# A cross-attention kernel of one core: P and V transposed by VectorE blocks and quadrant transfers instead of TensorE

**Profile.** One profiled execution on the slowest core, in us unless ns is written; L12 is line 12 of the kernel. 1 busy time (PEld: TensorE's weight loads), 2 busy tenths in 40 slices (PEclk: granted clock), 3 DMA queues, 4 the chain that ended last, 5 costly groups with the idle time before them and its releaser, 6 DMA issues.

```text
span 619.9 us, 9238 instructions
## 1 busy us (share of the span) xinstructions
PE 602.0 (97%) x3019; PEld 501.2 (81%) x3019; DVE 435.0 (70%) x902; ACT 285.7 (46%) x526; POOL 1.4 (0%) x6
## 2 busy tenths in 40 slices
PE   6989999999999999999999999999999999999977
PEld 4668888888888888888888888888888888888755
DVE  5799578493957839396987748385774838586787
ACT  6646263451626345263736334262634436172652
POOL 0000000000000000000000000000000000000000
PEclk9999999999999999999999999999999999999989
DMA  8855124050411405141562305151230514025250
GB/s 264 317 161 174 49 65 138 0 169 34 158 45 61 143 0 169 35 152 53 185 188 62 111 32 170 34 165 38 71 116 16 169 34 169 34 91 181 69 171 34
DMA packets 35554, 67.04 MB, mean 108 GB/s; under 512 B 4112, under 2 KB 4496, under 8 KB 35280
## 3 DMA queue, kind: packets, MB, share of 16 engines
q1 hardware_dynamic: 35248, 64.73, 32.6%
q0 software_dynamic: 288, 2.10, 0.9%
HBM read 66.28 MB, written 0.52 MB: 108 GB/s over the span
## 4 chain that ended last, share of the span: by engine, by line
PE 91%; DVE 4%; DMA 2%; ACT 1%; SPq 0%; issue 0%; DVEq 0%
PE pa L323 9%; PE pa L322 9%; PE pa L324 9%; PE pk L324 9%; PE pk L322 9%; PE pk L323 9%; PE ps L322 7%; PE ps L324 7%; PE ps L323 7%; PE pa L407 4%; PE py L322 2%; PE py L324 2%; PE py L323 2%; DMA raw<-ctx_u_dram 2%; PE pa L357 2%; PE ps L375 1%
## 5 line engine op out<-in xcount | busy, mean ns | idle before, releaser
L322 PE MATMUL pk<-ctx_hi,wk_lo 128*128 128x512 f32 x256 | 103.4, 404 | 5.5 <-DVE ctx_lo L793 5.5
L891 DVE CUSTOM_DVE_ANT_0 soft<-ps,maskt 128x512 f32<-128x512 f32 x64 | 43.8, 687 | 84.5 <-PE pa L357 74.0
L322 PE MATMUL pa<-ctx_hi,wv_lo 128*128 128x512 f32 x256 | 101.3, 396 | 0.4 <-DVE wv_lo L793 0.4
L324 PE MATMUL pk<-ctx_hi,wk_hi 128*128 128x512 f32 x256 | 101.0, 395 | 0.0
L323 PE MATMUL pk<-ctx_lo,wk_hi 128*128 128x512 f32 x256 | 100.7, 393 | 0.0
L323 PE MATMUL pa<-ctx_lo,wv_hi 128*128 128x512 f32 x256 | 100.3, 392 | 0.0
L324 PE MATMUL pa<-ctx_hi,wv_hi 128*128 128x512 f32 x256 | 100.2, 391 | 0.0
L793 DVE TENSOR_TENSOR w_lo<-raw,w_hi 128x512 fp32r<-128x512 f32 x128 | 79.8, 683 | 0.2
L611 ACT COPY soft<-pa 128x512 f32<-128x512 f32 x32 | 18.7, 584 | 125.8 <-PE pa L324 125.7
L594 ACT CAST w_hi<-raw 128x512 fp32r<-128x512 f32 x128 | 72.8, 623 | 5.6 <-DMA raw<-wq_u_dram 2.9
L322 PEld LDWEIGHTS pk<-ctx_hi,wk_lo 128*128 128x128 f32 x256 | 48.4, 189 | 15.2 <-DVE ctx_lo L793 5.5
(11 more groups left out here) (161 smaller groups left out, 1020.6 us busy)
## 6 DMA issues: line engine op xcount, KB each, us to landing
raw<-wkv_u_dram SPq DMA_DIRECT2D x64, 256.0 KB, 3.5
raw<-wq_u_dram SPq DMA_DIRECT2D x64, 256.0 KB, 3.8
raw<-wo_u_dram SPq DMA_DIRECT2D x64, 256.0 KB, 3.5
raw<-ctx_u_dram SPq DMA_DIRECT2D x32, 256.0 KB, 4.1
raw<-tab_i_dram SPq DMA_DIRECT2D x4, 258.0 KB, 4.5
maskt<-mask_dram SPq DMA_DIRECT2D x4, 256.0 KB, 5.2
ctx_hi<-tab_e_dram POOLq DMA_DIRECT2D x1, 1024.0 KB, 5.1
ctx_lo<-tab_e_dram POOLq DMA_DIRECT2D x1, 1024.0 KB, 6.9
```

What stands on the lines that cost most here:

```text
L322: nc.tensor.matmul(acc, st_lo, mv_hi, start=first, stop=False)
L324: return nc.tensor.matmul(acc, st_hi, mv_hi, start=False, stop=last)
L891: nc.vector.tensor_tensor_reduce(out=blk(soft, i), in0=blk(ps, i % 2), in1=blk(maskt, i % 2), scale=1.0, scalar=LOWEST, op0=ALU.add, op1=A ...
```

**Old kernel.**

| | before |
|---|---|
| time, median of 3 runs | 623.81 us (623.26 to 625.09) |
| span of the profiled execution | 619.9 us |
| PE busy | 602.0 us (97%), 3019 instructions |
| PE weight loads busy | 501.2 us (81%) |
| VectorE (DVE) busy | 435.0 us (70%) |
| ScalarE (ACT) busy | 285.7 us (46%) |
| GpSimd (POOL) busy | 1.4 us |
| chain that ended last | PE 91%, DVE 4%, DMA 2%, ACT 1% |
| DMA | 67.04 MB, mean 108 GB/s, engines 32.6% + 0.9% busy |

**Task.**

```python
# x: (2, 64, 1024); ctx: (2, 1024, 1024); 32 query heads, 8 key/value heads, head size 128
q = rope((layernorm(x) @ wq) heads)          # (2, 32, 64, 128)
k = rope((ctx @ wk) heads)                   # (2, 8, 1024, 128), shared by 4 query heads each
v = (ctx @ wv) heads                         # (2, 8, 1024, 128)
attn = softmax(q @ k.T / sqrt(128) + mask)
x = x + (attn @ v) @ wo
x = x + autocorrelation(layernorm(x))
x = x + lora_experts(layernorm(x))
```

**Change tried.** TensorE no longer transposes P (in steps 0 to 14) or V (in any step). VectorE transposes both in blocks of 32x32 (`nc.vector.transpose`): V straight from PSUM (`v_flip`), P from `soft` after the division by the row sum, into `tp`. A block transpose leaves the 32-partition quadrants in the wrong places, so 16 DMAs (4x4 pairs of quadrants) move them: `exchange_p` on the SyncE queue (64 KB each, into `soft`), `exchange_v` on the GpSimd queue (32 KB each, into half of `vx`). The pieces are read by ScalarE and VectorE with strided views when they split them into hi and lo. ScalarE's copy of raw V is gone.

The order in a step changes: all four scores first (into four different PSUM halves), then both halves of K's projection, Q's or the output's, the first half of V's, and only then the weighing, with the second half of V's projection in its gaps. The output projection of a head comes one step later. Half of each Q or O weight block is loaded early, half late. To make room in SBUF, Q of batch 1 and O of batch 0 are saved to DRAM and brought back, one head at a time, on the GpSimd queue. The last step still turns P on TensorE.

```diff
-        q1 = sb("q1", HKV * G * SQ)
-        o0 = sb("o0", HKV * G * SQ)
+        tp = sb("tp", 2 * SK)
+        vx = sb("vx", 2 * SK)
+        qst, ost = sb("qst", G * SQ), sb("ost", G * SQ)
         q_hi, q_lo = sb("q_hi", G * SQ, F32R), sb("q_lo", G * SQ, F32R)
-        o_hi, o_lo = sb("o_hi", G * T, F32R), sb("o_lo", G * T, F32R)
         xt_hi, xt_lo = sb("xt_hi", CH * T, F32R), sb("xt_lo", CH * T, F32R)
+        o_hi, o_lo = xt_hi[:, 0:G * T], xt_lo[:, 0:G * T]
...
+        def score_bank(i):
+            return (blk(ps, 0), blk(ps, 1), blk(pa, 0), blk(pk, 1))[i]
+        def p_part(i):
+            return soft.rearrange("p (x m i) -> p x m i", x=8, m=8)[:, :, 2 * i:2 * i + 2]
+        def pt_view(t, i):
+            return blk(t, i % 2).rearrange("p (c x i) -> p x c i", c=2, x=8)
+        def v_part(b):
+            return vf.rearrange("p (a m i) -> p m a i", a=4, m=8)[:, 4 * b:4 * b + 4]
+        def chunks_of(t, b):
+            return blk(t, b).rearrange("p (m a i) -> p m a i", m=4, a=4)
...
+            def exchange_p(s):
+                sp.wait_ge(p_tr, 2 * s + 2)
+                for a, c in moves:
+                    sp.dma_start(soft[quad(c), :].rearrange("p (t a f) -> p t a f", t=2, a=4)[:, :, a],
+                                 tp[quad(a), c * UW:(c + 1) * UW].rearrange("p (t f) -> p t f", t=2)
+                                 ).then_inc(p_in, 16)
...
                 load_wv(step, s + 1)
+                exchange_p(s)
                 load_wk(step, s + 2)
-            step = Step(HKV - 2, HKV - 2)
-            load_w(step, wq_u, HKV - 1)
+                load_w_early(step, wq_u, s + 2)
...
+            def exchange_v(m, again=True):
+                pool.wait_ge(vtr, KB * m + KB)
+                if again:
+                    pool.wait_ge(v_l, KB * m)
+                for a, c in moves:
+                    pool.dma_start(vf[quad(c), a * 2 * P:(a + 1) * 2 * P],
+                                   vt[quad(a), c * 2 * P:(c + 1) * 2 * P]).then_inc(v_in, 16)
+            def save_q(m):
+                pool.wait_ge(q_h, 2 * m + 2)
+                pool.dma_start(q_d[m], qst[:, :]).then_inc(q_saved, 16)
+            def save_o(s):
+                pool.wait_ge(o_raw, s + 1)
+                pool.dma_start(o_d[s], ost[:, :]).then_inc(o_saved, 16)
+            def restore_q(m):
+                pool.wait_ge(q_l, m)
+                pool.dma_start(qst[:, :], q_d[m - HKV]).then_inc(q_back, 16)
+            def restore_o(s):
+                pool.wait_ge(o_used, s - HKV)
+                pool.dma_start(ost[:, :], o_d[s - HKV]).then_inc(o_back, 16)
+            save_q(0)
+            exchange_v(0, again=False)
+            for s in range(HKV - 1):
+                save_q(s + 1)
+                save_o(s)
+                exchange_v(s + 1)
...
+            def weigh_and_v(s):
+                weigh(s, 0)
+                weigh(s, 1)
+                v_project(s + 1, 1, chunks=range(0, 4))
+                weigh(s, 2)
+                weigh(s, 3)
+                v_project(s + 1, 1, chunks=range(4, CH))
...
+            def step_0(s, at, first=False):
                 step = Step(s, at)
+                scores(s, None if first else (o_raw, s))
+                k_project(s + 1, 0, step.wk_now(1).count(1))
+                k_project(s + 1, 1)
+                q_project(s + 1, step.w_now)
                 v_project(s + 1, 0, step.wv(1).count(1))
                 q_transposes(s + 1)
+                weigh_and_v(s)
...
+            step, before = Step(s, s), Step(s - 1, s - 1)
+            scores(s, (o_raw, s))
+            k_project(s + 1, 0, step.wk_now(1).count(1), ctx_at=lambda c: before.ctx(c).count(0))
+            v_project(s + 1, 0, step.wv(1).count(1))
+            k_project(s + 1, 1, ctx_at=lambda c: step.ctx(c).count(0))
+            weigh_and_v(s)
+            def step_1(s, at, o_left):
+                step = Step(s, at)
+                scores(s, o_left)
+                k_project(s + 1, 0, step.wk_now(1).count(1))
+                k_project(s + 1, 1)
+                if at > HKV:
+                    out_project(s - 1, step.w_now, final=False)
+                v_project(s + 1, 0, step.wv(1).count(1))
+                if at == STEPS - 2:
+                    v_project(s + 1, 1, chunks=range(0, 4))
+                    weigh(s, 0)
+                    weigh(s, 1)
+                    v_project(s + 1, 1, chunks=range(4, CH))
+                    weigh(s, 2)
+                    weigh(s, 3)
+                else:
+                    weigh_and_v(s)
...
+            s = STEPS - 1
             step = Step(s, s)
+            scores(s, (o_l, s - HKV))
+            out_project(s - 1, step.w_now, final=False, js=range(0, 6))
+            turn(s, 0)
+            turn(s, 1)
+            out_project(s - 1, step.w_now, final=False, js=range(6, W_U))
             for i in range(4):
                 weigh(s, i)
                 if i < 2:
                     turn(s, i + 2)
+            out_project(s, step.w_last, final=True)
...
             def v_his(m, again=True):
+                act.wait_ge(v_in, 256 * m + 256)
+                if again:
+                    act.wait_ge(pv, 4 * m)
                 for b in range(KB):
-                    act.wait_ge(vtr, KB * m + b + 1)
-                    if again:
-                        act.wait_ge(pv, 4 * m)
-                    nc.scalar.copy(blk(v_hi, b), blk(pa, b)).then_inc(v_h, 1)
+                    nc.scalar.copy(chunks_of(v_hi, b), v_part(b)).then_inc(v_h, 1)
...
+            def pt_his(s, quarters, first=False):
+                for i in quarters:
+                    if i == 0:
+                        act.wait_ge(p_in, 256 * s + 256)
                     if i >= 2 or not first:
                         act.wait_ge(pv, 4 * s + i - 1)
+                    nc.scalar.copy(pt_view(pt_hi, i), p_part(i)).then_inc(pt_h, 1)
...
+            def v_flip(m, b):
+                dve.wait_ge(vproj, KB * m + b + 1)
+                nc.vector.transpose(vt.rearrange("p (c m i) -> p m c i", c=4, m=8)[:, 4 * b:4 * b + 4],
+                                    blk(pa, b).rearrange("p (m c i) -> p m c i", m=4, c=4)).then_inc(vtr, 1)
...
+                    if flip:
+                        dve.wait_ge(prob, 2 * s + t + 1)
+                        nc.vector.transpose(tp.rearrange("p (c t m i) -> p t m c i", c=4, t=2, m=8)[:, t],
+                                            blk(soft, t, SK).rearrange("p (m c i) -> p m c i", m=8, c=4)
+                                            ).then_inc(p_tr, 1)
...
+            def step_0(s, at):
                 step = Step(s, at)
+                softmax(s, 0)
                 divide(s)
+                for j in range(W_LATE):
+                    unit(step.w_late(j), w_hi, w_lo, W_LATE + j)
+                rotate(s + 1, 0)
                 for j in range(WV_U):
                     unit(step.wv(j), wv_hi, wv_lo, j)
+                k_lo_next(s + 1, 0)
+                v_los(s)
+                pt_los(s, (0, 1))
+                rotate_q(s + 1)
+                rotate(s + 1, 1)
+                if at == LAST0:
+                    for j in range(WK_U):
+                        unit(step.wk(j), wk_hi, wk_lo, j)
+                k_lo_next(s + 1, 1)
+                q_lo_0(s + 1)
                 pt_los(s, (2, 3))
+                v_flip(s + 1, 0)
+                if at == LAST0:
+                    for j in range(CH):
+                        unit(step.ctx(j), ctx_hi, ctx_lo, j)
+                else:
+                    for j in range(WK_U):
+                        unit(step.wk(j), wk_hi, wk_lo, j)
+                    for j in range(W_LATE):
+                        unit(step.w_early(j), w_hi, w_lo, j)
+                v_flip(s + 1, 1)
```

More of the change, by code:

```diff
@@ L234, in load_wk, with load_w_late, load_w_early @@
                     load_unit(step.wk(i), wkv_u[head, i])
-            def load_w(step, table, head):
-                for j in range(W_U):
-                    load_unit(step.w(j), table[head, j])
+            def load_w_late(step, table, head):
+                for j in range(W_LATE):
+                    load_unit(step.w_late(j), table[head, W_LATE + j])
+            def load_w_early(step, table, head):
+                for j in range(W_LATE):
+                    load_unit(step.w_early(j), table[head, j])
             def load_mask(b):
@@ L258, in _ @@
                 load_pro(FIRST_WK1 + i, wkv_u[1, i])
-            with sp.Fori(0, HKV - 2) as s:
+            for i in range(W_LATE):
+                load_pro(FIRST_WK1 + WK_U + i, wq_u[1, i])
+            with sp.Fori(0, LAST0) as s:
                 step = Step(s, 0)
-                load_w(step, wq_u, s + 1)
+                load_w_late(step, wq_u, s + 1)
                 load_wv(step, s + 1)
+                exchange_p(s)
                 load_wk(step, s + 2)
-            step = Step(HKV - 2, HKV - 2)
-            load_w(step, wq_u, HKV - 1)
+                load_w_early(step, wq_u, s + 2)
```

(255 more changed lines are left out.)

301 lines of the change are left out of this document (127 added, 174 removed).

**Effect.** Run time stayed within half a per cent, up by 0.32%.

The kernel got 0.3% slower: 625.35 us (median of 20 runs, 621.68 to 627.34) against 623.12 us (20 runs, 621.21 to 625.09); ratio 1.0032, 95% interval 1.0018 to 1.0046. The two profiled executions have spans of 625.3 and 619.9 us.

The account below looks back on a forecast made before the run. TensorE, busy 97% of the span, was taken to bound the kernel. 41 us of transposes saved, less waits of 8, 10 and 5 us, gave 18 us gained, from 623.8 to 606 us, range 588 to 630.

Parts of the forecast that it names:

- The transposes cost 0.45 us for four, 41 us in all: On TensorE, 368 of 384 transposes of P and V go: 92 x 0.45 = 41 us, at most, off the path.
- VectorE gets about 3.5 us more a step, and becomes nearly as full as TensorE: On VectorE, about 3.5 us more per step, 28 of some 34 us, assuming 1.1 us per 128x1024 transpose pass.
- 16 issues at 0.46 us, 7.4 us for an exchange of P: Exchange of P: 16 issues at 0.46 us, 7.4 us, and some 2.5 us to land.
- the exchange of V on GpSimd: Exchange of V on GpSimd: 16 issues at about 0.6 us, 9.6 us plus landing.
- 0.6 us of waits in each of 13 normal steps, 8 us: Normal steps: both exchanges end shortly before the weighing, some 24 us in; 0.6 us waits in 13 steps, 8 us.
- The two steps between the batches wait about 5 us each: The two steps between the batches have less work ahead of the weighing and wait about 5 us each.
- The last step waits 5 us for V: Last step: V needed about 9 us in, its exchange takes over 12 us and the split: 5 us wait.
- The prediction had 23 us back: Waits returned: 8 us in 13 normal steps, 10 in the two between the batches, 5 in the last.
- The strongest way to the other side: Exchanges several us longer or block transposes at half speed: VectorE's order 38 us a step, kernel near 645; slower 0.17.

**Why the prediction was wrong.**

The prediction was 606 us (588 to 630), faster at 0.78; the kernel took 625.35 us against 623.12 before.

**The main cause.** At the boundary between the batches (step 7 of 0 to 15) four context loads stand behind the exchange of P, the 16 small DMAs that put the transposed blocks in place, in SyncE's queue. That exchange waits until P is flipped and then takes 10.2 us to issue, so the loads leave 11 to 15 us after VectorE had freed their slots (the splits that free them end between 292 and 298 us, the loads go from 307.0 on). TensorE waits 9.65 us for them in the middle of a projection, then 4.6 us for P's split, which comes after K's rotation on VectorE, and works at half clock for a while after each. The step took 46.5 us where it had taken 30.3. With the loads issued first and nothing else changed, the kernel took 615.8 us: 9.6 us less, enough by itself to turn slower into faster (0.988 of before), and half of the 19 us by which it missed the 606.

**What is behind both that and most of the other waits: the number of issues.** With four of the 16 pieces of P the kernel took 598.8 us; with all 16 issues but an eighth of the bytes it took 622.3. So it is 12 issues more of 0.6 us one after the other in each step, and not the traffic, that cost some 23 of the 26.5 us between 625.3 and 598.8. The 9.6 us above are not on top of these: the same issues are what the loads waited for.

**The sum, term by term.**

- "The transposes cost 0.45 us for four, 41 us in all": right. Steps of batch 0 went from 36.3 to 33.6 us and those of batch 1 from 35.85 to 33.2 where nothing waited, 2.7 us each, six times 0.45.
- "VectorE gets about 3.5 us more a step, and becomes nearly as full as TensorE": right in size (24.8 to 28.2 us in a step of batch 0; the transpose of 128x1024 took 1.25 us where 1.1 was assumed), and without consequence in a normal step: with four pieces of P in place of 16 it held none up. The Trainium skill, in "Vector Engine (DVE) Microarchitecture Reference", section "The reshape front-end and per-opcode configuration", says that a block transpose sustains one element per cycle and lane. The rows agree so far as the time goes with the elements of a row: 1.25 us for 1024 of them, 0.71 us for 512, where a split of 512 took 0.69.
- "16 issues at 0.46 us, 7.4 us for an exchange of P": wrong in size. The price was read from loads of 128 partitions from HBM; a move of 32 partitions from SBUF to SBUF took 0.597 us and 0.64 from one to the next, 10.2 us. For the exchange of V on GpSimd I had 9.6 us; it took 8.7 in step 14.
- "0.6 us of waits in each of 13 normal steps, 8 us": it was 5.1 in step 0, 1.0 in steps 1 to 6 together and 7.1 in steps 9 to 13, 13 us in all, mostly for the split of P that the longer exchange makes late; with four pieces in place of 16 all but 0.1 us of it went.
- "The two steps between the batches wait about 5 us each": **the step that failed.** Step 8 lost 4.6 us, as said. Step 7 lost 18.9 against the 27.6 us that its work takes: 4.6 at the weighing, the kind of wait that the 5 us stood for, and on top of it 9.65 for the context and about 4 by the clock, for which the sum had nothing. I had followed P to the weighing and VectorE's order, but not what the exchange holds up on its own queue: its wait and its 10 us stand ahead of every later load in SyncE's program. In a normal step six loads go ahead of it and what follows is needed a step later; in step 7 what follows is needed at once.
- "The last step waits 5 us for V": too small, and the reason wrong. TensorE waited 0.8 us for V there. Step 14 lost 5.4 us, for weights of the output projection that VectorE must split ahead of O and of the next softmax. The rest lost 2.9, of which about 2.3 is the half clock behind that wait (granted 0.50 over 4.6 us). With O's split moved ahead of the weights the kernel took 626.5 us: the wait of 5.3 us became one of 4.65 us behind the next scores.

Summed: 40.5 us off in steps 0 to 14, and 0.9 + 5.1 + 1.0 + 18.9 + 4.6 + 7.1 + 5.4 + 2.9 = 45.9 us back (0.9 is ahead of step 0): 5.4 us, which is what the two profiled executions differ by. The prediction had 23 us back; of the 23 that it lacked, 13.5 are in the two steps between the batches.

**The strongest way to the other side**, as the prediction had it (exchanges several us longer than thought, VectorE's chain grows to 38 us a step), had the right source, the length of the exchange (10.2 us of issues, not 7.4), but the wrong place: steps 1 to 6 and 9 to 13 took 33.7 to 35.7 us, not 38. Steps 1 to 6 had the slack (1.0 us lost in all), steps 9 to 13 lost 7.1 us, and the large loss came where something else stood in the same queue.

The Trainium skill says in "Perfetto Trace Analysis", section "What 'DMA-bound' means", that when the issuing engine's track is solid with DMA slices the window is descriptor generation and large descriptors are what matter. That the window is not the moving of data agrees with this case: pieces of 64 KB and of 8 KB both took 0.597 us to issue, and the chain of waits has these issues at 21%. That the size of the descriptors is what matters is not borne out: a piece with runs of a row an eighth as long, and one with half as many runs (0.591 us), issued as slowly, and of what was tried only fewer DMAs gained much. The Trainium skill, in "DMA: Bandwidth & Descriptors", section "Issuing engines are not separate DMA queues", has issuing from several engines save only the sequencer's time, "which is usually small relative to the DMA itself"; here one issue of 0.6 us stands against 2.1 us of landing, but sixteen of them take 10.2 us one after the other while the landings overlap, and that time is the one that counts. P's issues were not moved to another engine in these runs, so what that would give was not tried.

**What to carry to other kernels.**

When a change puts a group of DMAs that waits for computed data into a queue that also carries loads, list for every step, the odd ones at boundaries above all, which loads stand behind it and when they are needed: the cost is the wait plus the issues, not the transfer. Price small DMAs by count, from a row of the same kind (partitions, source and destination), and not from a large load. And when TensorE is the full engine, cutting its work pays what the rows say, 2.7 us a step here, as long as each term that could stop it once for long is followed through; here one step lost 18.9 us, nearly half of the 40.5 that the transposes of all steps were worth.

**What the runs showed of the hardware.**

- A DMA of 32 partitions, SBUF to SBUF, takes SyncE's queue 0.60 us (0.64 from start to start), whether it moves 64, 32 or 8 KB and one or two runs of a row. Loads of 128 partitions from HBM (256 KB) took 0.33 us in the same queue. A like piece on GpSimd took 0.50 to 0.53.
- The bytes of the exchange cost little: with 8 KB a piece in place of 64 the kernel took 3 us less, and a piece landed 1.8 us after its issue in place of 2.1, with the DMA engines about half busy.
- A stop of TensorE by 9.65 us was followed by work at half clock (granted 0.61 over 311.4 to 316.3 us, 0.50 over 320.8 to 325), which cost about 4 us by my estimate from these stretches (that stop and the 4.6 us one after it): matmuls of 512 columns came 0.43 us apart in place of 0.23, and 12 of 256 columns 0.21 in place of 0.12. Behind the stop of 5.3 us it was granted 0.50 over 575.4 to 580 us.
